# A vision tower in one kernel: the first stage embeds one tile ahead from the second pass to the eighth, and the ninth pass embeds six tiles in place of seven

**Profiler page.** The page is one execution under the profiler, slowest core; times in us unless marked ns, Lnnn a source line. Parts: engine busy times, 40 slices in busy tenths (PEclk is TensorE's granted clock), DMA queues, the critical chain, the costliest instruction groups (busy, mean ns, idle before and its releaser), DMA issues.

```text
span 987.8 us, 24869 instructions
## 1 busy us (share of the span) xinstructions
PE 908.6 (92%) x8176; PEld 782.1 (79%) x8176; DVE 745.2 (75%) x2853; ACT 679.2 (69%) x1420; POOL 542.5 (55%) x988
## 2 busy tenths in 40 slices
PE   7677999999999999998789899999999999999877
PEld 5566888888888888887677788888888888887666
DVE  4677878788878878777777677878887887878673
ACT  1367777777777777776566777777777777777642
POOL 4534564647566564736627456464756656474442
PEclk9988999999999999999999999999999999999989
DMA  7411121212121121212102012121212111000000
GB/s 197 139 49 49 49 61 46 62 46 63 44 68 50 53 61 46 61 45 69 41 30 78 29 53 62 45 62 45 63 44 69 50 54 45 13 13 14 14 13 29
DMA packets 32834, 52.53 MB, mean 53 GB/s; under 512 B 4812, under 2 KB 19644, under 8 KB 32708
## 3 DMA queue, kind: packets, MB, share of 16 engines
q1 hardware_dynamic: 32708, 50.94, 17.0%
HBM read 41.30 MB, written 9.63 MB: 52 GB/s over the span
## 4 chain that ended last, share of the span: by engine, by line
PE 40%; ACT 4%; issue 4%; DVE 4%; POOL 1%; DVEq 0%; ACTq 0%; POOLq 0%
PE near_ps L659 8%; PE mixed_ps L796 8%; PE mixed_ps L786 7%; PE mixed_ps L646 6%; PE scores_ps L717 2%; ACT relu L912 2%; PE near_ps L732 2%; PE turn_ps L672 2%; PE turn_ps L673 1%; PE mixed_ps L750 1%; PE mixed_ps L751 1%; PE mixed_ps L794 1%; ACT y L880 1%; PE mixed_ps L762 1%; PE mixed_ps L761 1%
## 5 line engine op out<-in xcount | busy, mean ns | idle before, releaser
L912 ACT ACTIVATE relu<-scores_ps,c_prob 98x784 uint16<-98x784 f32 x384 | 349.6, 911 | 149.2 <-PE scores_ps L717 122.4
L659 PE MATMUL near_ps<-we,x_sb 128*128 128x192 f32 x1176 | 262.5, 344 | 7.4 <-DMA x_sb<-in_x 4.2
L997 POOL TENSOR_TENSOR ve<-mv,const_sb 128x1 f32<-128x1 f32 x294 | 61.0, 207 | 296.8 <-DVE mv L1351 283.5
L659 PEld LDWEIGHTS near_ps<-we,x_sb 128*128 128x128 f32 x1176 | 196.8, 198 | 17.7 <-DMA x_sb<-in_x 8.2
L1000 POOL TENSOR_TENSOR rs<-ve,const_sb 128x1 f32<-128x1 f32 x294 | 175.4, 597 | 23.0
L1017 POOL TENSOR_TENSOR expd<-econst,below 128x8 f32<-128x8 f32 x98 | 163.5, 1671 | 35.8 <-DVE below L1281 35.8
L1192 DVE TENSOR_SCALAR prob<-relu 98x784 bf16<-98x784 uint16 x384 | 151.1, 394 | 8.9 <-ACT relu L912 0.7
L796 PE MATMUL mixed_ps<-w_sb,hid 128*128 128x192 f32 x784 | 147.9, 333 | 0.0
L796 PEld LDWEIGHTS mixed_ps<-w_sb,hid 128*128 128x128 f32 x784 | 127.4, 193 | 1.3
L1167 DVE TENSOR_SCALAR xn<-h,mv,rs 128x192 f32<-128x192 f32 x196 | 73.8, 377 | 34.1 <-POOL rs L1000 34.0
L947 ACT ACTIVATE hid<-mixed_ps,b_sb 128x384 f32<-128x384 f32 (+1 forms) x128 | 73.2, 588 | 35.5 <-PE mixed_ps L786 34.6
(11 more groups left out here) (157 smaller groups left out, 2192.8 us busy)
## 6 DMA issues: line engine op xcount, KB each, us to landing
x_sb<-in_x SPq DMA_DIRECT2D x97, 384.0 KB, 3.0
out<-out_sb SPq DMA_DIRECT2D x98, 96.0 KB, 1.6
we<-in_tok_w SPq DMA_DIRECT2D x6, 96.0 KB, 2.1
x_sb<-in_x SPq DMA_DIRECT2D x6, 64.0 KB, 1.9
w_sb<-in_w SPq DMA_DIRECT2D x1, 384.0 KB
hid<-in_w_qkv SPq DMA_DIRECT2D x1, 288.0 KB, 5.4
hid<-in_w_qkv SPq DMA_DIRECT2D x2, 144.0 KB, 5.6
hid<-in_w SPq DMA_DIRECT2D x1, 256.0 KB
```

Source lines behind the costliest of these rows:

```text
L659: pe.matmul(dst, x_sb[:, tile % X_RING, j], we[:, j], start=j == 0, stop=False)
L912: act.activation(relu16[:, u % 2], scores_ps[0:KEYS, 2 * (u % VISIT):2 * (u % VISIT) + 2, 0:2 * SEQ], ACT.Relu, scale=c_prob[0:KEYS, :]).t ...
```

**Old kernel.**

| | us |
|---|---|
| median of 3 runs | 990.59 (989.65 to 992.17) |
| the profiled execution, span | 987.8 |
| TensorE busy | 908.6 (92%) |
| VectorE busy | 745.2 (75%) |
| ScalarE busy | 679.2 (69%) |
| GpSimd busy | 542.5 (55%) |
| mean granted TensorE clock | 0.981 |

**Task.**

```python
h = layernorm(patches(x) @ W.T + b) * ln_w + ln_b          # 12544 tokens x 192
a = layernorm(h)
q, k, v = split(a @ Wqkv.T)                                # 12 heads of 16
q, k, v = (s * round(clip(t / s, -4, 3)) for t, s in ...)  # q also * 16 ** -0.5
attn = s_attn * round(clip(q @ k.T / 196 / s_attn, 0, 7))
o = s_after * round(clip(attn @ v / s_after, -4, 3))
h = h + o @ Wproj.T + bproj
f = layernorm(h)
p = softmax((f @ enc_w + enc_b) @ sw_w + sw_b); e = argmax(p)
h = h + (gelu(f @ w1[e] + b1[e]) @ w2[e] + b2[e]) * max(p)
```

**Change tried.** The end of the first stage's tiles becomes a function. For groups 1 to 7 it gives one tile more than before, so group 1 embeds seven tiles, groups 2 to 7 embed six each that start one tile further on, and group 8 embeds six. The entry for the sixth tile in the table of turns for seven tiles goes from slot 20 to slot 19, since group 1 meets a turn of the second stage in slot 20 and a slot may hold only one kind.

```diff
+AHEAD = 7
...
+def embedded_until(group):
+
+    return -(-TOK * (group + 1) // TT) + (1 if 1 <= group <= AHEAD else 0)
...
         self.start = TOK * offset
-        self.first1, self.first2 = -(-self.start // TT), self.start // TT
-        self.n1 = -(-(self.start + TOK) // TT) - self.first1
+        self.first1, self.first2 = embedded_until(offset - 1), self.start // TT
+        self.n1 = embedded_until(offset) - self.first1
         self.n2 = (self.start + TOK) // TT - self.first2
...
-TURN2_7 = [10, 11, 13, 15, 17, 20, 23]
+TURN2_7 = [10, 11, 13, 15, 17, 19, 23]
```

**Outcome.** The edit saved 0.81% of the run time.

The changed kernel takes 982.02 us (median of 4 runs, 981.32 to 985.46), beside 990.77 us before: a ratio of 0.9919, 95% interval 0.9900 to 0.9938.

The account below looks back on a forecast made before the run. The prediction took TensorE to bound the kernel, busy 54.0 of 55.7 us in a steady pass. Its terms, -3.5 (pass 8), -0.7 (clock dip) and +1.5 (pass 1), summed to -2.7 us: 987.9 us, range 985.0 to 991.5.

Parts of the forecast that it names:

- the boundaries of the passes: Pass i = 8 read as 60.4 us, 4.7 us over steady, and i = 1 as 61.5 us; 3.5 us taken back in i = 8.
- The tile's own work: In pass i = 8: about 2.0 us of weights and patches, 0.25 us for the bias, 0.5 us for its turn; 2.7 us.
- The waits around it: In pass i = 8: TensorE's 2.6 us before QKV products and 2.6 us before turns partly close; 0.8 us of the 3.5.
- Pass 1: In i = 1, not all of the added tile fits into TensorE's 11.6 us of idle time; 1.5 us added.
- The dip in pass 9: In i = 9, the dip of the clock may go with fewer gaps; 0.7 us less.
- The slower case: Tile in i = 1 costs near 5 us at low clock, i = 8 gives back only 1.5 us: 994 us; slower 0.11.
- Steady passes: Groups 2 to 7 embed six tiles, one tile further on; almost no wait there to save, so nothing counted.

**Why the prediction was wrong.**

**The main cause.** Pass 8 of the kernel before took 69.4 us; with its seventh embedded tile gone it takes 61.2 us. These 8.2 us are more than the whole gain of 7.5 us in the profiled launches. A full pass, with all three stages in it, pays some 6 to 8 us for a seventh embedded tile. Pass 1, to which the tile went, pays next to nothing once the passes beside it and the clock are counted in. The run that shows it gets ahead in pass 4 in place of pass 1 and is otherwise the changed kernel: it took 991.05 us, as long as the kernel before (0.9994, 0.9975 to 1.0014), with its pass 4 at 62.1 us beside 55.8 steady and the first half of its pass 8 at 28.7 us in place of 35.2. Changing only the entry in the table of turns did nothing (990.43 us, ratio 0.9999). Why pass 1 is so cheap was not isolated: it has no third stage, and its clock changed too (below).

**The step that failed: the boundaries of the passes.** The prediction set pass 8 at 60.4 us, "4.7 us over steady", and took back 3.5 us of that. The period of 55.7 us was right, but the end of pass 1 had been put at 111 us, and pass 8 was found by counting periods from there. Cut where ScalarE evicts the first scores of a pass (24 such evictions a pass), pass 1 ended at 101.0 us and pass 8 started at 436.0, not 445.5; its first 9.5 us had been booked to pass 7. Pass 8 was 13.6 us over a steady pass, pass 1 took 52.0 us and not 61.5, and pass 9 65.4 and not 59.1. The two recurring QKV products by which the boundaries were said to be read, at 621.7 and 677.4 us, stand 4.8 us ahead of the starts of their next passes at 626.5 and 682.2 us; they give the period, not the start. Counting the evictions would have shown it. Whether the forecast would then have come out near 8 us is hindsight: of the 13.6 us, 5.4 us stayed, in a pass whose second stage still has seven tiles.

**The tile's own work: nearly right in size.** The prediction put 2.7 us on TensorE for embedding and turn. With the seventh tile, pass 4 holds TensorE busy about 3.5 us longer: 32.3 us in the first half beside 27.7 in that of pass 5, and 25.3 us in the second beside 26.4; pass 8 lost the same 3.5 us. Busy time is not yet cost: leaving out ten of the twelve weight matmuls of one tile in pass 8 of the kernel before brought 0.9982 (0.9966 to 0.9999), 0.1 to 3.4 us, where 10 x 0.163 us had been expected, but the half pass itself got only 0.6 us shorter while TensorE worked 1.6 us less in it.

**The waits around it were too small.** This is the term that was mis-sized. The prediction gave waits 0.8 us (3.5 less 2.7); in pass 4 they are 2.8 of the 6.3 us that the seventh tile costs, and in pass 8, where 8.2 us came back, 4.7 us. In pass 4 TensorE is idle 2.7 us in the first half, beside 0.9 us in that of pass 5, and 1.8 us in the second, beside 0.8 us. Part of it is pinned down: ScalarE had the eviction of the third tile one slot before its embedding ended and stood 4.25 us before it, with scores and GELU behind; moving this eviction and that of the fifth tile to the slot in which the embedding ends took 1.0 us off the first half of the pass (35.0 to 34.0 us). Embedding the sixth tile one slot later moved 1.1 us from one half to the other and saved 0.3 us. The remaining idle time, below 2 us, was not isolated. Nor was the further 1 to 2 us by which pass 8 (68.6 to 69.4 us in two profiles, 61.2 without the tile) gained more than pass 4 lost. It lies in the second half of pass 8 (34.2 to 32.5 us), where the turns' wait fell from 1.8 to 0.2 us and the experts' wait on the residual from 1.5 to 0.5 us; the seven tiles of the second stage in pass 8 are the likely reason, only argued.

The Trainium skill's Trainium Architecture — The Big Picture, section Inside one NeuronCore, says that every engine has its own instruction stream and that they meet only through semaphores. The trace agrees, and adds what an early wait costs: the scores' eviction, whose products had been issued at 230.16 us, came at 233.80 us, right after ScalarE's 4.25 us wait for the tile.

**Pass 1.** The prediction added 1.5 us. The profiles give a first half that is 7.3 us longer (27.1 to 34.4 us), with one wait of 5.1 us of a turn for a_b, which VectorE makes from an earlier turn in the same PSUM bank; a second half 3.7 us shorter (24.9 to 21.2); and a pass 2 that is 0.7 us shorter in its first half. Taken over passes 0, 1 and half of 2 the tile costs nothing that stands out from the scatter: with seven tiles in pass 1 this stretch ends at 131.6 and 130.6 us in two profiles, with six at 130.2, 131.7, 128.7, 133.0, 133.2 and 131.2 us. So the term should have been about zero, within some 2 us. The reason given for a small term was idle time of TensorE, and it is not shown to be the right one: without ten of the twelve matmuls of a tile of pass 1 the changed kernel took 982.45 us, no less than with them, but the clock in the first half of pass 1 was lower as well (0.81 beside 0.90).

What gives the first half's loss back is the clock, as far as the profiles tell. In the second half of pass 1, six profiles with six tiles have a mean granted clock of 0.80 to 0.85 and 24.9 to 25.3 us; the two with seven have 1.00 and 0.98, and 21.2 us. TensorE is busy 16.4 us there in place of 20.7, of which six fewer matmuls are about 1 us. All launches together point the same way. The three kernels that get ahead in pass 4, with six tiles in pass 1, had mean clocks of 0.980, 0.981 and 0.978 over ten launches each and the kernel before 0.979 over 44; the changed kernel had 0.987 over four, and 0.985 without the matmuls. Among the launches of one and the same kernel the time falls by 3 to 5 us for 0.01 of clock (a line fitted to each kernel with ten launches or more). By an estimate from that and the 0.008 between the two means, 2.5 to 4 us of the gain went with the clock: at the old clock the tile in pass 1 would not have been free. No run held the clock fixed, so this is a reading and not shown. Slices of 7 us of pass 1 before, where the clock stood at the lower of its two levels, 1.2 GHz, all through the second one shown:

```profile
core 0: us, PE busy (x) PEld busy (x) DVE busy (x) ACT busy (x) POOL busy (x), PEclk, DMA share, GB/s
61.00:68.00 7.00, 4.84 (x61) 4.20 (x60) 4.76 (x20) 5.19 (x9) 3.47 (x8) 0.91 0.21 74
68.00:75.00 7.00, 5.10 (x23) 3.84 (x22) 6.34 (x24) 2.88 (x7) 2.64 (x4) 0.50 0.13 25
75.00:82.00 7.00, 6.11 (x55) 5.06 (x55) 4.43 (x17) 4.24 (x9) 2.86 (x7) 0.62 0.14 43
```

and the same slices after:

```profile
61.00:68.00 7.00, 6.25 (x48) 5.40 (x48) 5.41 (x22) 4.00 (x8) 2.96 (x8) 1.00 0.33 112
68.00:75.00 7.00, 4.43 (x60) 3.36 (x59) 4.55 (x14) 4.26 (x10) 4.51 (x8) 1.00 0.21 60
75.00:82.00 7.00, 3.21 (x17) 2.52 (x18) 5.53 (x27) 1.99 (x6) 2.87 (x6) 0.76 0.14 54
```

TensorE was busy 4.84 of 7 us in the slice in which the clock fell. With the seventh tile it was busy 6.25 us in that slice, and the clock stayed until the third one, after a slice with 4.43 us. With ten of the tile's matmuls left out it was busy 5.34 us in that slice, and the clock was down to 0.52 in the next.

The Trainium skill's TensorE: Matmul & The Clock Gate, Part 1, says that the clock follows how busy the array has been lately and knows half rate and full rate only. The slices agree as far as they go: the clock fell in or after slices with less work (4.84, 4.43 and 5.34 us) and not after the one with 6.25 us, and the slice that lies wholly in the low stretch stands at 0.50. But work alone does not sort them: the slice from 89 to 96 us of the changed kernel without the ten matmuls had 4.41 us, and the clock stayed at 1.00.

**The dip in pass 9.** The prediction hoped for 0.7 us from it. In these two profiles it is 1.7 us (65.4 to 63.7 us, clock 0.97 to 1.00). But the dip moves about: with only the table's entry for one turn changed it fell into the first half of pass 9, and the changed kernel without a tile's ten matmuls had two, in passes 8 and 9. With seven embedded tiles in pass 8, three profiles of three have one dip in passes 8 and 9; with six, three of five have one or two. So where it falls is scatter of a launch, and that the change makes it rarer is not shown.

**The slower case**, 994 us, had the tile in pass 1 run at the low clock and pass 8 keep its waits. Pass 1 with its neighbours lost nothing that can be seen, and of pass 8's waits 4.7 us went. **Steady passes** were given no gain for working one tile ahead, and had none: passes 2 to 7 took 335.0 us before and 334.6 us after.

**What to carry to other kernels.**

In a software pipeline find each pass by counting an instruction that occurs a fixed number of times in it, and check that the passes add up to the span, before a pass is called long or short. A pass that runs over the steady period has its excess as the price list: the item that makes it irregular can cost about double its own work (here 6.3 us in a full pass, for 3.5 us of TensorE's time), through the timetable made for it. Moving it to a pass in which a stage is missing was free here, in one case, with a clock that stood higher afterwards. When one engine's table evicts something in an earlier slot than the other engine's table makes it, the engine's later work waits too: 4.25 us here, and putting it right gave the half pass 1.0 us back.

**What was not expected of the hardware.**

The scatter between launches goes with the mean granted clock, as a tendency. Launches of the kernel before took 993.15 us at 0.972 and 987.09 us at 0.984; of the changed kernel, 985.46 us at 0.983 and 981.32 us at 0.990. A dip at otherwise full clock lengthened a half pass by about 1.6 us: 33.2 us at 0.95 beside 31.6 us at 1.00, for the second half of pass 9.
